# Attention masks in slots 2 to 5: from added products on TensorE to a minimum on VectorE

**Trace summary.** One profiled execution on the slowest core, in us unless ns is written; L12 is line 12 of the kernel. 1 busy time (PEld: TensorE's weight loads), 2 busy tenths in 40 slices (PEclk: granted clock), 3 DMA queues, 4 the chain that ended last, 5 costly groups with the idle time before them and its releaser, 6 DMA issues.

```text
span 818.2 us, 17776 instructions
## 1 busy us (share of the span) xinstructions
PE 758.5 (93%) x6320; PEld 617.3 (75%) x6320; DVE 523.1 (64%) x2338; ACT 397.4 (49%) x739; POOL 103.8 (13%) x166
## 2 busy tenths in 40 slices
PE   4888999999999999999999989798998999999997
PEld 3455887878787787877888866566666688897987
DVE  6686756665667755656565577787778866654232
ACT  1444444453445677676776633323242454544543
POOL 7495132120000000000100001010000101000000
PEclk9779999999999999999999987999798999999999
DMA  6627201000001310000000001000000000000000
GB/s 162 180 65 190 80 26 53 1 2 1 1 7 52 98 54 2 1 1 2 1 2 2 1 14 52 14 1 2 0 2 1 1 2 1 7 2 8 2 8 7
DMA packets 22294, 22.70 MB, mean 28 GB/s; under 512 B 3248, under 2 KB 16064, under 8 KB 22208
## 3 DMA queue, kind: packets, MB, share of 16 engines
q1 hardware_dynamic: 22208, 21.57, 9.5%
HBM read 21.04 MB, written 0.52 MB: 26 GB/s over the span
## 4 chain that ended last, share of the span: by engine, by line
PE 83%; DVE 10%; issue 3%; ACT 3%; DMA 0%; SPq 0%; ACTq 0%; DVEq 0%
PE ybank L550 25%; PE hbank L550 23%; PE smax L550 13%; PE sexp L550 12%; PE cbank L550 8%; DVE smax L1092 2%; DVE qm_stack L1112 2%; PE cbank L685 1%; DVE acc L1247 1%; ACT probs L905 1%; DVE q_lo L1033 1%; DVE row_max L1092 1%; PE cbank L692 0%; PE smax L569 0%; PE hbank L569 0%
## 5 line engine op out<-in xcount | busy, mean ns | idle before, releaser
L905 ACT ACTIVATE probs<-sexp 128x1024 f32<-128x1024 f32 x96 | 98.3, 1024 | 129.8 <-PE sexp L550 129.8
L943 ACT ACTIVATE hidden<-hbank,hid_bias 128x256 f32<-128x256 f32 x256 | 100.3, 475 | 77.1 <-PE hbank L550 76.9
L550 PE MATMUL ybank<-down_a,hidden 128*128 128x128 f32 x1024 | 129.4, 279 | 1.6 <-DVE acc L1247 1.6
L550 PEld LDWEIGHTS ybank<-down_a,hidden 128*128 128x128 f32 x1024 | 119.2, 192 | 8.1 <-issue 2.3
L1092 DVE CUSTOM_DVE_ANT_0 smax<-smax,mask 128x256 f32<-128x256 f32 x224 | 88.2, 455 | 53.2 <-PE smax L550 47.8
L550 PE MATMUL hbank<-normed_hi,up_hi 128*128 128x256 f32 x384 | 116.4, 303 | 1.4 <-ACT hidden L943 1.3
L550 PE MATMUL hbank<-normed_lo,up_hi 128*128 128x256 f32 x384 | 108.0, 281 | 0.0
L550 PE MATMUL hbank<-normed_hi,up_lo 128*128 128x256 f32 x384 | 107.9, 281 | 0.0
L1247 DVE SCALAR_TENSOR_TENSOR acc<-ybank,gate_use,acc 128x128 f32<-128x128 f32 x224 | 68.0, 345 | 50.6 <-PE ybank L550 50.2
L550 PE MATMUL smax<-k_stack,q_stack 32*128 32x256 f32 x480 | 62.8, 336 | 22.2 <-DVE qm_stack L1112 17.7
L550 PEld LDWEIGHTS hbank<-normed_hi,up_hi 128*128 128x128 f32 x384 | 72.6, 189 | 9.7 <-issue 7.0
(11 more groups left out here) (204 smaller groups left out, 1319.9 us busy)
## 6 DMA issues: line engine op xcount, KB each, us to landing
up_in<-in_up_w SPq DMA_DIRECT2D x24, 256.0 KB, 2.7
pre_act<-in_mask SPq DMA_DIRECT2D x16, 256.0 KB, 2.9
glu_w<-in_glu_w SPq DMA_DIRECT2D x3, 512.0 KB, 4.9
x<-in_x SPq DMA_DIRECT2D x4, 128.0 KB, 4.2
ctx_t<-in_ctx_t SPq DMA_DIRECT2D x4, 128.0 KB, 4.1
out<-x SPq DMA_DIRECT2D x4, 128.0 KB, 1.8
wk<-in_wk SPq DMA_DIRECT2D x4, 64.0 KB, 2.8
wv<-in_wv SPq DMA_DIRECT2D x4, 64.0 KB, 2.6
```

Of the source, the lines that this page charges most:

```text
L550: return nc.tensor.matmul(o, lhs, rhs, **kw)
L905: last = act.activation(probs[:, k % PROBS, :, :, :].rearrange("p j t n -> p (j t n)"), sexp[:, :, :].rearrange("p j n -> p (j n)"), ACT.Exp)
L943: last = act.activation(hidden[:, done % 2, 2 * u + c, :], hbank[:, u, c * S:(c + 1) * S], func, bias=hid_bias[layer][:, e, 2 * u + c:2 * ...
```

**Timings so far.**

- Median of 3 runs: 823.04 us (822.61 to 827.25)
- Profiled execution: 819.93 us, span 818.2 us
- TensorE matmul busy: 758.5 us (93%)
- VectorE busy: 523.1 us (64%)
- ScalarE busy: 397.4 us (49%)
- Granted TensorE clock, 90 to 325 us: 1.00
- Chain that ended last: TensorE 83%, VectorE 10%, issue 3%, ScalarE 3%

**Reference program.**

```python
scores = jnp.einsum('bhqd,bhkd->bhqk', qh, kh) / jnp.sqrt(jnp.float32(D_K))
scores = jnp.where(mask[:, None] == 0, jnp.float32(-1000000000.0), scores)
attn = jax.nn.softmax(scores, axis=-1)
...
x = x + jnp.tanh(g_xattn[0]) * _L0_xattn_ref(_layernorm(x, axis=-1), ctx_1024, ctx_1024, mask_BxSxS2_ik1, ...)
x = x + jnp.tanh(g_ffn[0]) * _L0_ffn_ref(_layernorm(x, axis=-1), L0_ffn_Wr, L0_ffn_W1, L0_ffn_W2)
```

**Patch.** In slots 2 to 5 the two mask products are left out, and the first score product of each half starts the bank anew. VectorE takes the minimum of the second scores and a limit, writes it to `probs`, and ScalarE takes the exponential there in place. The limit is made once a phase, over the transposed mask: a product with ones counts the masked keys of each query (as a sum of -2^100) into a free bank, and VectorE adds -1/256 of that sum to the mask. TensorE waits for the minimum instead of the exponential before it writes `sexp` again.

```diff
+        def limiting(n):
+            return LAG <= n < LANES + LAG
...
+        def row_bank(n):
+            return ybank[:, 0:S] if filling(n - 1) else ybank[:, S:2 * S]
...
                     if n or s:
-                        pe.wait_ge(exp_done, STEPS * n + s)
-                    for j in range(2):
-                        score_bias(mm, sexp[:, j, :], b, layer)
+                        before = n if s else n - 1
+                        if limiting(before):
+                            pe.wait_ge(limited, limits_before(before) + (s if s else STEPS))
+                        else:
+                            pe.wait_ge(exp_done, STEPS * n + s)
+                    if not limiting(n):
+                        for j in range(2):
+                            score_bias(mm, sexp[:, j, :], b, layer)
...
-                                      qm_stack[strip(h), h // GH % 2, :], start=False, stop=(t == TT - 1),
+                                      qm_stack[strip(h), h // GH % 2, :], start=limiting(n) and t == 0, stop=(t == TT - 1),
...
+                    if e == EXPERTS - 1 and limiting(n + LAG + 1):
+                        count_masked(n + LAG + 1)
...
+                def count_masked(n):
+                    pe.wait_ge(ident_made, 5)
+                    pe.wait_ge(mask_made, masks_for(n))
+                    if filling(n - 1):
+                        pe.wait_ge(qm_ready, GROUPS * n - 1)
+                    for t in range(TT):
+                        last = mm(row_bank(n), ones_b[:, :], mask[n % LANES][1][:, t, :], start=(t == 0), stop=(t == TT - 1))
+                    last.then_inc(masked_counted, 1)
...
+                    elif limiting(n):
+                        act.wait_ge(limited, limits_before(n) + s + 1)
+                        p = probs[:, k % PROBS, :, :, :].rearrange("p j t n -> p (j t n)")
+                        last = act.activation(p, p, ACT.Exp)
...
+                def make_limit(n):
+                    dve.wait_ge(masked_counted, n - LAG + 1)
+                    if filling(n - 1):
+                        dve.wait_ge(max_turned, GROUPS * n)
+                    else:
+                        dve.wait_ge(y_psum, experts_before(n - LAG))
+                    m = mask[n % LANES][1][:, :, :]
+                    dve.scalar_tensor_tensor(out=m, in0=row_bank(n).unsqueeze(1).broadcast_to([P, TT, S]), scalar=-1.0 / S, in1=m,
+                                             op0=ALU.mult, op1=ALU.add).then_inc(limit_ready, 1)
+
+                def limit_scores(n, s):
+                    k = STEPS * n + s
+                    dve.wait_ge(exp_psum, k + 1)
+                    if s == 0:
+                        dve.wait_ge(limit_ready, n - LAG + 1)
+                    if k >= PROBS:
+                        dve.wait_ge(pv_done, (k - PROBS) // 2 + 1)
+                    p = probs[:, k % PROBS, :, :, :].rearrange("p j t n -> p j (t n)")
+                    limit = mask[n % LANES][1][:, :, :].rearrange("p t n -> p (t n)").unsqueeze(1).broadcast_to([P, 2, PAIR])
+                    dve.tensor_tensor(p, sexp[:, :, :], limit, ALU.min).then_inc(limited, 1)
...
+                        if nxt is not None and limiting(nxt) and s == STEPS:
+                            make_limit(nxt)
...
+                        if a is not None and limiting(a) and s >= 2:
+                            limit_scores(a, s - 2)
```

More of the change, by code:

```diff
@@ L119, in flamingo_layers @@
         ident_b = sb("ident_b", [P, P], BF16)
+        ones_b = sb("ones_b", [P, P], BF16)
         spread_two = {"q": sb("spread_q_high", [P, GROUPS, P], F32R), "k": sb("spread_k_high", [P, GROUPS, P], F32R)}
@@ L233, in flamingo_layers @@
         mask_made, stored = sem("mask_made"), sem("stored")
+        masked_counted, limit_ready, limited = sem("masked_counted"), sem("limit_ready"), sem("limited")
         k_proj, v_proj, q_proj = sem("k_proj"), sem("v_proj"), sem("q_proj")
@@ L293, in flamingo_layers, with limits_before @@
         mask_steps = {(0, 0): 1, (1, 2): 2, (1, 7): 3, (2, 2): 4, (2, 7): 5, (3, 2): 6, (4, 2): 7}
+        def limiting(n):
+            return LAG <= n < LANES + LAG
+        def limits_before(n):
+            return sum(STEPS for m in range(n) if limiting(m))
+        def row_bank(n):
+            return ybank[:, 0:S] if filling(n - 1) else ybank[:, S:2 * S]
         def masks_for(n):
@@ L416, in make_masks @@
                         pool.wait_ge(exp_psum, STEPS * (b + 1))
+                        if limiting(b):
+                            pool.wait_ge(limited, limits_before(b + 1))
                     for o in range(2):
@@ L513, in _ @@
                 pool.tensor_copy(ident_b[:, :], ident[:, :]).then_inc(ident_made, 1)
+                pool.memset(ones_b[:, :], 1.0).then_inc(ident_made, 1)
                 for e in range(EXPERTS):
@@ L804, in _ @@
                                 max_scores(a, s + 1)
+                            if s == STEPS and limiting(nxt):
+                                count_masked(nxt)
                             if s % 2 == 0 and 2 <= s <= STEPS:
```

**Effect.** New time over old: 1.0214, so slower.

The changed kernel took 842.07 us (median of 6 runs, 841.56 to 845.97), the kernel before 825.39 us (822.61 to 827.57, 6 runs, three of them measured together with the change). The ratio is 1.0214, with a 95% interval of 1.0181 to 1.0247: slower by about 17 us. Ratios compare fast runs alone, since some executions of a kernel are slower as a whole, and so need not equal the ratio of the medians. The forecast was 838 us.

What follows compares the result with a forecast made beforehand. TensorE was taken as the limit, busy 46.32 of 47 us. From 823 us: less 6 for products, plus 6 for inner minima, 16.5 for slot ends and 1 for counting, about 840; with slack 838 us, range 827 to 848.

Steps and rivals of the forecast that it cites:

- The products on TensorE: Steps 2, 4 and 6: removing 32 pairs of mask products, 17 us in all, keeps only 12 times 0.53, or 6 us.
- The minima in the inner steps: Minima ahead of the next step's maxima on VectorE lose 1.1 us per slot at step 7, perhaps 0.4 at 3 and 5: 6 us.
- The slots' ends: At slot ends q_stack slips about 5 us; three ends with a new limit cost 4.5 us, the fourth 3: 16.5 us.
- Making the limit ahead of the low part of k, k_lo,: At a slot's end, making the limit waits for the last down products and delays spreading k by 1.5 us.
- ScalarE does the exponentials: At a slot's end, exponentials wait for minima behind heads_out and logits, ahead of normed_hi and q_stack; q_stack slips about 5 us.
- the 2 us that the forecast took off for slack: Part of the slips may close in the slack behind them, so the sum of about 840 us became 838.

**Why the prediction was right, and which of its terms were mis-sized.**

The kernel became slower, as forecast, by 17 us (ratio 1.0214), where 15 were forecast. Below, a slot's end is the stretch from the first product of the next phase's keys to the copy of its queries, q_stack, and its inner part is the rest. The main cause is the place of the last three minima of each slot. They fall in the end, where keys and queries of the next phase are projected, split, spread and copied, in turns between TensorE, VectorE and ScalarE. With the last three pairs put back to mask products the kernel took 826.74 us, not measurably different from before (ratio 1.0017, 0.9967 to 1.0066), though 20 of 32 minima stayed. In the profiles slots 2 to 5 are 19.8 us longer with all minima and 3.9 us longer with these 20.

- **The products on TensorE are worth 6 us, not 17, by the even steps alone.** Right, in size and in place. Without the products and with nothing in their place the kernel took 815.63 us against 822.60, 7 us less, and in slot 4 steps 2, 4 and 6 gained 0.42, 0.54 and 0.53 us, steps 3 and 5 nothing.
- **The minima in the inner steps give the 6 us back, 1.1 us of it in each slot at step 7.** Right. The inner parts of slots 2 to 5 ended 1.2 us shorter than before (forecast 0), against 6.7 us without any mask. In slot 4 the turn of the maxima came 0.28 us later than before, where the scores of step 6 had come 0.81 us earlier, so 1.09 us went in between. The profile shows TensorE's wait there one instruction earlier than forecast, at the turn of the sums: 0.98 us for ScalarE, whose copy of the sums stood behind an exponential that had waited for a minimum. VectorE would have held it about as long, for its last work on the maxima ended only 0.17 us before their turn.
- **The slots' ends cost 16.5 us: 4.5 at each of the three where a new limit is made, 3 at the fourth.** Right for the three, too small for the fourth. The four ends grew from 34.16 to 55.17 us, by 21.0 us: by 5.0 at each of the first three and by 6.1 at the fourth. Counted as the forecast counted, up to the scores of the next slot's second step, the end of slot 4 cost 4.56 us. So the term that was mis-sized most is the fourth end, by 3 us.
- **Making the limit ahead of the low part of k, k_lo, costs 1.5 us at those three ends.** Too large in this kernel. With the limit made a step later, keys were spread 0.8 us sooner and the ends were 54.40 us in all, 0.8 us less, though the limit's 0.69 us then stood ahead of the last minimum. The end without a limit grew most. Only with the last three minima gone did making the limit and counting come near it, with 1.3 us at each end.
- **ScalarE does the exponentials, which wait for minima, ahead of the copies normed_hi and q_stack.** Right. With the copies moved ahead of those exponentials, and no minimum moved, the ends shrank from 55.17 to 41.90 us. In the whole it is worth less, for the last exponential then stood ahead of ScalarE's first work in slot 6, which took 4.9 us more: 6.6 of the 19.8 us came back, and the kernel took 834.29 us, still 13.7 more than its kernel before. The Trainium skill, "PSUM — Partial Sum Buffer", section "Engine vs sequencer instructions", says that the queues of ScalarE and VectorE are strictly first in, first out; the trace agrees, with normed_hi starting at 238.00 us, as the exponential issued at 237.03 ends, though TensorE had turned its source by 236.80.
- **What the sum left out: the granted clock.** The forecast took every price at full clock. After TensorE's idle time of 1.56 us ahead of the spreading of k, the granted clock fell to 0.50, and it stayed there through a further wait. With TensorE kept busy through these waits by unused products the clock stayed at 1.00, and the four slots took 3.8 us less in the profiled executions, the ends only 1.6 of them; the kernel took 840.66 us, no nearer to its own kernel before (ratio 1.0234). The clock is a minor part.

In the four slots the forecast's terms add up to 17.5 us, and 19.8 were measured: 3.1 more at the fourth end, 0.5 more at the other three together, and 1.2 less in the inner parts. Of the 2 us that the forecast took off for slack, nothing shows in the slots. That the whole kernel is only 16.7 us slower comes from outside them, where single profiles differ by some us, so that 838 us lies as near to 842 is in part chance.

The clock of the end of slot 4 in the changed kernel, in windows of 1 us (length, PE, PEld, DVE, ACT, POOL, clock, DMA share, GB/s):

```profile
234.00:235.00 1.00, 0.00 (x0) 0.00 (x0) 1.00 (x5) 0.00 (x0) 0.00 (x0) 1.00 0.00 0
...
236.00:237.00 1.00, 0.79 (x7) 0.49 (x5) 1.00 (x2) 0.00 (x0) 0.00 (x0) 0.77 0.00 0
237.00:238.00 1.00, 0.80 (x4) 0.53 (x4) 1.00 (x1) 0.97 (x2) 0.00 (x0) 0.50 0.00 0
238.00:239.00 1.00, 0.31 (x2) 0.31 (x2) 0.37 (x2) 0.64 (x3) 0.00 (x0) 0.50 0.00 0
239.00:240.00 1.00, 1.00 (x6) 1.00 (x6) 0.38 (x3) 0.00 (x0) 0.00 (x0) 0.50 0.00 0
...
243.00:244.00 1.00, 1.00 (x13) 0.59 (x6) 0.00 (x0) 1.00 (x3) 0.00 (x0) 0.82 0.00 0
244.00:245.00 1.00, 1.00 (x10) 0.89 (x8) 0.78 (x6) 0.63 (x2) 0.00 (x0) 1.00 0.00 0
```

That 0.50 is 1.2 GHz, and 1.00 is 2.4 GHz. The Trainium skill, "TensorE: Matmul & The Clock Gate", section "What's actually happening", says that half rate is the default and activity lifts it; this trace agrees, with 0.50 after the waits and 1.00 again by 244 us, after TensorE had been fully busy from 239 us on.

What stays open: how the loss divides between VectorE's order and ScalarE's is known only for one change of ScalarE's order. A kernel with VectorE's minima moved behind k_stack and the logits was not tried. With six minima instead of five in each slot, the sixth cost 2.84 us at the end of slot 5 and nothing at those of slots 2 to 4. Why, was not tried. That making the limit covers it in slots 2 to 4 would fit, but is only argued.

**What to carry to other kernels.**

Work moved from the engine that is the limit to an idle one costs by its place in that engine's queue, not by its busy time: the inner parts were as long with 20 of these minima as before (159.42 against 159.32 us), so they gave back no more than leaving out their products had won, and the last 12 made most of the loss. Where a step is inserted between two engines, look at what stands behind the consumer in its own queue (here three copies behind three exponentials); the end of a stage, where engines take turns, is the place to keep the old path. Turning the queue's order moves such a cost as well as removing it: with three copies ahead of the waiting exponentials, 4.9 of the 11.5 us won were lost again in the next slot, so a stage is judged together with the one behind it. And remove the work with nothing in its place first: it gave 7 us, and a minimum in their place can hardly win more.

**What the runs showed of the hardware that was not expected.**

- In slot 4 TensorE's granted clock fell to 0.50 a little over 1 us after an idle stretch of 1.56 us, though TensorE had been busy again for most of the time between; it stayed there for some 7 us. With 12 and 6 unused products of 128x256 in the waits it stayed at 1.00.
- The exponential over 128x1024 took 1058 ns with `probs` as source and 1025 ns with the PSUM bank `sexp` as source: with its source out of PSUM, and in place, it was not shorter.
- The q_stack copy at the end of slot 0 started 2.6 us later in the changed kernel's profile (47.95 against 45.34 us), with nothing but a memset added ahead of it. In the kernel without the second mask, with nothing changed ahead of it, it started 1.9 us later, and that at the end of slot 1 3.3 us later. So single profiles differ by some us at the start.
